# A graph network's second layer: the gathers of the edge sums run beside the scan, the nodes in 14 groups, and the product of the nodes' own features in the edge phase

### What is the reference?

```python
h = jnp.maximum(_layernorm(x, axis=-1), 0.0)          # x after the attention layer
e = jnp.concatenate([h[src], edge_attr_64], axis=1)   # 200000 x 128
e = jax.nn.relu(_bn(e @ W1a + b1a, g1a, be1a)) @ W2a + b2a
s = jax.ops.segment_sum(e, dst, num_segments=12500)   # 12500 x 128
n = jnp.concatenate([h, s], axis=1)
n = jax.nn.relu(_bn(n @ W1b + b1b, g1b, be1b)) @ W2b + b2b
out = x + n                                           # _bn takes mean and variance over all rows
```

### Which lines change?

Node `n` of group `g` now lies in partition `(n - 896 g) / 7`, so that a group holds 896 nodes that follow each other; `counts` and `ends` are brought into that order through DRAM. The sums of a chunk are stored over the first half of that chunk's place in `z_store`, and the gathers read them there. For each group the kernel works out in which chunk its last edge lies, and GpSimd waits in the scan phase for the copy of that chunk plus two; groups 0 to 12 are gathered there, group 13 in the node phase. The gathered rows have a place for all nodes, where `x_sb` and `h_sb` lay; `x` waits in DRAM (`x1_nodes`). The product by `w1b_top` is made in the edge phase, four groups ahead of the first chunk and one ahead of each of the next ten pairs of chunks, and goes through DRAM (`z1_store`). In the node phase VectorE adds it to the product by `w_sum`, straight from the banks.

```diff
+        x1_nodes = dram("x1_nodes", [NP, D])
+        node_counts = dram("node_counts", [NP])
+        z1_store = dram("z1_store", [P, NP])
+        node_ends = dram("node_ends", [NP])
...
-        z_store = dram("z_store", [C, P, CE])
+        z_rows_d = dram("z_rows_d", [C * CE + 1, HID])
+        z_store = z_rows_d[1:C * CE + 1, :].rearrange("(c p k) d -> c p (k d)", p=P, k=J)
         even_table = dram("even_table", [EP // 2, HID])
-        sum_table = dram("sum_table", [EP // 2 + 1, HID])
...
+        nodes = sb("nodes", [P, NC * (2 * D + 1)])
+        x_sb = nodes[:, 0:NC * D].rearrange("p (i d) -> p i d", d=D)
+        h_sb = nodes[:, NC * D:NC * (2 * D + 1)].rearrange("p (i d) -> p i d", d=D + 1)
+        got_sums = nodes[:, 0:NP].rearrange("p (i d) -> p i d", d=HID)
...
+                for table_, tile in ((node_counts, counts), (node_ends, ends)):
+                    sp.dma_start(table_.rearrange("(p i) -> p i", i=NC), tile[:, :]).then_inc(s_byp, 16)
+                sp.wait_ge(s_byp, 32)
+                for table_, tile in ((node_counts, counts), (node_ends, ends)):
+                    sp.dma_start(tile[:, :].rearrange("p (g r) -> p g r", r=G),
+                                 table_.rearrange("(g p r) -> p g r", p=P, r=G),
+                                 allow_slow_non_contiguous=True).then_inc(s_byg, 16)
...
+                sp.dma_start(need, node_ends.rearrange("(g n) -> n g", n=P * G)[P * G - 1:P * G, :],
+                             allow_slow_non_contiguous=True).then_inc(s_byg, 16)
...
+                def load_h(g):
+                    b, n = h_buffer(g)
+                    freed(sp, s_hq, max(0, g - 1) if isinstance(g, int) and g <= AHEAD else g)
+                    sp.dma_start(h_in[b][:, :, 0:D],
+                                 h1_table.rearrange("(g p r) d -> g p r d", p=P, r=G)[g]).then_inc(s_hl[b], 16)
+
+                def store_h(g):
+                    b, n = h_buffer(g)
+                    sp.wait_ge(s_hzc, g + 1)
...
+                load_h(1)
                 load(0, 0, 0)
-                def turn(t):
+                for g in range(AHEAD):
+                    if g + 2 <= AHEAD:
+                        load_h(g + 2)
+                    store_h(g)
+                sp.wait_ge(s_xb, 1)
+                sp.dma_start(x1_nodes.rearrange("(p i) d -> p i d", i=NC), x_sb).then_inc(s_byp, 16)
+                def turn(t, left=0):
                     load(t * 2 + 1, 1, t * Q)
+                    if left:
+                        store_h(t + (AHEAD - 1))
+                        if left > 1:
+                            load_h(t + AHEAD)
                     store(t * 2, 0, t)
                     load(t * 2 + 2, 0, t * Q + Q)
                     store(t * 2 + 1, 1, t)
...
+                def h_part(g, used):
+                    b, n = h_buffer(g)
+                    pe.wait_ge(s_hl[b], n * 17 + 17)
+                    for i in range(G):
+                        last = nc.tensor.transpose(banks[0:WR, i * P:(i + 1) * P], h_in[b][:, i, :], ident[:, :])
+                    last.then_inc(s_hq, 1)
+                    pe.wait_ge(s_hqc, g + 1)
+                    freed(pe, s_hzc, g)
+                    freed(pe, s_zb[1], used)
+                    for k in range(2):
+                        last = nc.tensor.matmul(bank[2 + k][:, 0:H], w1b_top[:, :], h_tr[:, k * H:(k + 1) * H],
+                                                start=True, stop=True)
+                    last.then_inc(s_hz, 1)
+
+                def turn(t, more=False):
+                    if more:
+                        h_part(t + (AHEAD - 1), t * Q)
...
-                in_turns(pe, C // 2, turn)
+                for g in range(AHEAD):
+                    h_part(g, 0)
+                turn(0)
...
+                def h_part(g, following):
+                    b, n = h_buffer(g)
+                    act.wait_ge(s_hq, g + 1)
+                    nc.scalar.copy(h_tr, banks[0:WR, 0:GP]).then_inc(s_hqc, 1)
+                    if following is not None:
+                        count_column(following)
+                    act.wait_ge(s_hz, g + 1)
+                    freed(act, s_hzs[b], n * 16)
+                    nc.scalar.copy(z1_part[b].rearrange("f (k n) -> f k n", k=2),
+                                   banks[:, 2 * B:4 * B].rearrange("f (k n) -> f k n", k=2)[:, :, 0:H]).then_inc(s_hzc, 1)
...
+                def turn(t, left=0):
+                    if left:
+                        h_part(t + (AHEAD - 1), t + AHEAD if left > 1 else None)
...
-                V(nc.vector.tensor_tensor(x_sb[:, :, :], x_sb[:, :, :],
-                                          b2b_rows[:, :].unsqueeze(1).broadcast_to([P, NC, D]), ALU.add))
-
-
+                nc.vector.tensor_tensor(x_sb[:, :, :], x_sb[:, :, :],
+                                        b2b_rows[:, :].unsqueeze(1).broadcast_to([P, NC, D]), ALU.add).then_inc(s_xb, 1)
+
+                dve.wait_ge(s_byg, 48)
+                V(nc.vector.tensor_scalar(need, need, 1.0 / CE, None, ALU.mult))
+                V(nc.vector.tensor_copy(need_i, need))
+                V(nc.vector.tensor_copy(need_tmp, need_i))
+                V(nc.vector.tensor_tensor(need, need_tmp, need, ALU.is_lt))
+                V(nc.vector.tensor_tensor(need, need_tmp, need, ALU.add))
+                V(nc.vector.tensor_scalar(need, need, 1.0, 2.0, ALU.max, ALU.add))
+                V(nc.vector.tensor_copy(need_i, need))
...
+                V(nc.vector.tensor_scalar(empty[:, :], tmp_n[:, :], -1.0, 2.0 / J, ALU.add, ALU.mult))
+                V(nc.vector.tensor_copy(sum_i[:, :], empty[:, :]))
+                V(nc.vector.tensor_copy(ends[:, :], sum_i[:, :]))
+                V(nc.vector.tensor_tensor(empty[:, :], ends[:, :], empty[:, :], ALU.is_gt))
+                V(nc.vector.tensor_tensor(ends[:, :], ends[:, :], empty[:, :], ALU.subtract))
+                V(nc.vector.scalar_tensor_tensor(tmp_n[:, :], ends[:, :], J / 2.0, tmp_n[:, :], ALU.mult, ALU.add))
...
+        s_nrow = [sem(f"s_nrow{k}") for k in range(3)]
+
+        def sum_gathers(g):
+            for i in range(g * G, (g + 1) * G):
+                nc.gpsimd.indirect_dma_start(got_sums[:, i, :], None, z_rows_d,
+                                             bass.IndirectOffsetOnAxis(ap=sum_i[:, i:i + 1], axis=0)
+                                             ).then_inc(s_nrow[max(0, g - (NG - 3))], 16)
...
                 def store_sums(t, k):
                     sp.wait_ge(s_uc, chunk(t, k))
-                    sp.dma_start(sum_table[1:EP // 2 + 1, :].rearrange("(c p k) d -> c p (k d)", p=P, k=J // 2)[t * 4 + k],
-                                 sum_out[k % 2]).then_inc(s_us[k % 2], 16)
+                    sp.dma_start(z_store[t * 4 + k][:, 0:CE // 2], sum_out[k % 2]).then_inc(s_us[k % 2], 16)
...
+                sp.sem_inc(s_uc, 2)
...
+                for g in range(NG - 1):
+                    stored = nc.gpsimd.value_load(need_i[:, g:g + 1], min_val=3, max_val=C + 2)
+                    pool.wait_ge(s_zrs[1], 16 * (C // 2))
+                    pool.wait_ge(s_uc, stored)
+                    sum_gathers(g)
...
+        bn2 = work[:, 4 * GP:4 * GP + 12 * NG]
+        PARTS1 = [(0, 4), (4, 8), (8, 12), (12, NG)]
...
+        def product_banks(b):
+            return banks[:, (4 + 2 * b) * B:(6 + 2 * b) * B].rearrange("f (k n) -> f k n", k=2)[:, :, 0:H]
...
-                for b in range(2):
-                    pool.wait_ge(s_us[b], 16 * (C // 2))
-                for g in range(NG):
-                    b, t = g % 2, g // 2
-                    freed(pool, s_nt[b], t)
-                    for i in range(G):
-                        nc.gpsimd.indirect_dma_start(got_rows[b][:, i, :], None, sum_table,
-                                                     bass.IndirectOffsetOnAxis(ap=sum_i[:, g * G + i:g * G + i + 1], axis=0)
-                                                     ).then_inc(s_nrow[b], 16)
+                sum_gathers(NG - 1)
...
+                    pe.wait_ge(s_ntd, group(t, b))
+                    freed(pe, s_nzc, group_before(t, b, 2))
                     for k in range(2):
-                        nc.tensor.matmul(bank[4 + k][:, 0:H], w_sum[:, :], sums_t[b][:, k * H:(k + 1) * H],
-                                         start=True, stop=False)
-                        last = nc.tensor.matmul(bank[4 + k][:, 0:H], w1b_top[:, :], nodes_t[b][:, k * H:(k + 1) * H],
-                                                start=False, stop=True)
-                    last.then_inc(s_nz[b], 1)
+                        last = nc.tensor.matmul(bank[4 + 2 * b + k][:, 0:H], w_sum[:, :], sums_t[b][:, k * H:(k + 1) * H],
+                                                start=True, stop=True)
+                    last.then_inc(s_nz, 1)
 
                 staggered(pe, NG // 2, transposed, multiplied)
+                pe.wait_ge(s_nzc, NG)
...
-                def laid_out(t, b):
-                    freed(act, s_nt[b], t)
```

(211 more changed lines are left out.)

22 lines of the change are left out of this document (9 added, 13 removed).

### What does the profiler show before the change?

The page is one execution under the profiler, slowest core; times in us unless marked ns, Lnnn a source line. Parts: engine busy times, 40 slices in busy tenths (PEclk is TensorE's granted clock), DMA queues, the critical chain, the costliest instruction groups (busy, mean ns, idle before and its releaser), DMA issues. The chain is left out here.

```text
span 4852.4 us, 51224 instructions
## 1 busy us (share of the span) xinstructions
PE 2718.0 (56%) x13018; PEld 1777.0 (37%) x13018; DVE 2251.1 (46%) x6941; ACT 1625.4 (33%) x3301; POOL 3264.6 (67%) x3445
## 2 busy tenths in 40 slices
PE   4344444444444444305777777777777777566657
PEld 3344334433333444202333333333333333333335
DVE  6666666666666666562222222222222222578842
ACT  4222222223333222222333333333333333466643
POOL 3777777777777777677777777777777777540043
PEclk7666666666666666557888888888888888655567
DMA  3222222222222222224444444444444444699931
GB/s 81 61 57 55 54 53 53 53 53 54 53 53 53 53 53 54 56 47 106 130 130 130 130 134 135 134 132 132 131 130 130 130 130 130 243 364 328 326 140 52
DMA packets 412981, 549.21 MB, mean 113 GB/s; under 512 B 292001, under 2 KB 292834, under 8 KB 387744
## 3 DMA queue, kind: packets, MB, share of 16 engines
q1 hardware_dynamic: 302832, 428.95, 27.2%
q0 software_dynamic: 109824, 120.01, 11.9%
q10 hardware_dynamic: 304, 0.03, 0.0%
HBM read 280.11 MB, written 268.62 MB: 113 GB/s over the span
## 5 line engine op out<-in xcount | busy, mean ns | idle before, releaser
L272 POOL DMA_INDIRECT work<-node_table,idx x1568 | 1484.4, 947 | 540.6 <-issue 464.1
L272 POOL DMA_INDIRECT big<-h_table,idx x1568 | 1482.8, 946 | 494.9 <-issue 472.4
L705 PE MATMUL banks<-tgt_n,big 128*128 128x98 f32 x3136 | 619.2, 388 | 897.9 <-ACT big L570 897.9
L1138 DVE BATCH_NORM_STATS2 work<-banks 128x512 f32 (+1 forms) x392 | 273.8, 698 | 1445.2 <-PE banks L1034 1445.1
L705 PEld LDWEIGHTS banks<-tgt_n,big 128*128 128x128 f32 x3136 | 602.8, 300 | 914.8 <-ACT big L570 914.8
L1087 ACT COPY big<-banks 128x512 f32<-128x512 f32 x392 | 404.7, 1032 | 802.0 <-PE banks L1038 800.1
L1025 PE MATMUL banks<-ident,big 128*128 128x128 f32 x1568 | 280.8, 322 | 655.0 <-DMA big<-h_table,idx 654.6
L654 DVE SCALAR_TENSOR_TENSOR work<-work,expo 128x65 f32<-128x65 f32 x1568 | 453.8, 289 | 75.0 <-ACT work L581 1.7
L1025 PEld LDWEIGHTS banks<-ident,big 128*128 128x128 f32 x1568 | 203.2, 162 | 759.7 <-DMA big<-h_table,idx 641.1
L576 ACT ACTIVATE expo<-expd 128x32 f32<-128x32 f32 x98 | 22.5, 229 | 1364.5 <-DVE expd L642 1364.5
L1034 PE MATMUL banks<-big,w1a 128*128 128x512 f32 x784 | 456.6, 667 | 11.1 <-ACT big L1082 11.1
(11 more groups left out here) (226 smaller groups left out, 3129.0 us busy)
## 6 DMA issues: line engine op xcount, KB each, us to landing
z_store<-big SPq DMA_DIRECT2D x98, 1024.0 KB, 4.1
big<-z_store SPq DMA_DIRECT2D x98, 1024.0 KB
att_sums<-work SPq DMA_DIRECT2D x98, 528.0 KB
even_table<-work SPq DMA_DIRECT2D x98, 512.0 KB, 5.2
sum_table<-work SPq DMA_DIRECT2D x98, 512.0 KB, 4.4
big<-in_edge_attr_dram SPq DMA_DIRECT2D x97, 512.0 KB
work<-node_table,idx POOLq DMA_INDIRECT x1568
big<-h_table,idx POOLq DMA_INDIRECT x1568
```

The lines of the kernel that those rows point to most:

```text
L272: nc.gpsimd.indirect_dma_start(tile, None, table_, bass.IndirectOffsetOnAxis(ap=idx[b][:, i:i + 1], axis=0)).then_inc(signal, 16)
L705: last = nc.tensor.matmul(scores_of(j), hot_t[:, j * P:(j + 1) * P], tgt_n[:, :], start=True, stop=True)
L1138: nc.vector.bn_stats(bn[:, n(q)], bank[2 + q % 2][:, :]).then_inc(s_zb[b], 1)
```

### How fast was the old version?

| | before |
|---|---|
| time, median of 3 | 4856.38 us (4855.40 to 4856.88) |
| the profiled execution: time, span | 4854.16 us, 4852.4 us |
| edge phase | begins at about 2190 us, ends at about 4180 us |
| scan phase | first scan at 4191.95 us, last copy of sums from 4660.14 us, 1.01 us long |
| node phase, with gathers | 4664.99 us to the end of the statistics |
| output stage (the 196 products by `W2b`) | from 4805.57 us, 42.09 us |
| GpSimd busy | 3264.6 us (67%) |
| TensorE, VectorE, ScalarE busy | 2718.0 us (56%), 2251.1 us (46%), 1625.4 us (33%) |

### What happened to the run time?

Run time went down by 1.5%.

| | before | after |
|---|---|---|
| time, median | 4855.89 us (4 runs) | 4782.68 us (4 runs, 4781.14 to 4783.19) |
| ratio | | 0.9849 (0.9831 to 0.9866) |
| the profiled execution: time, span | 4854.16 us, 4852.4 us | 4781.14 us, 4779.4 us |

What follows compares the result with a forecast made beforehand. The sum gathers were taken to set the pace at the kernel's end. Statistics 75 us sooner, less 7 us given back, made 68 us: likeliest 4788 us, range 4772 to 4812.

Steps and rivals of the forecast that it cites:

- The sum gathers: End of the kernel: 98 gathers, 1.25 us each, set the pace, filling about 122 us; 91 move under the scans.
- the short group: Node phase: each group at VectorE's pace, two adds and two statistics, 3.4 us, taken as 3.7 us with hand-overs.
- The pace of a group: Node phase: 3.7 us a group with hand-overs, so 52 us for 14 groups.
- The opening of the node phase: After the scans: group 12's seven gathers end near 4668, so the node block opens some 4 us later, about 4669.
- The filling: Node phase: 5 us of filling on top of the groups' 52 us, putting the statistics at 4726.
- What was to be given back: Losses set against the 75 us: scans nothing, first edge chunks some 5 us, tail of the stores 2 us.
- Scans under contention: Scan phase: scans should lose nothing with gathers beside them; ten chunks took 48 us either way.
- The 5 us at the start of the edge phase: Edge phase: four products and the node store ahead of it may hold back the first chunks by some 5 us.
- The 2 us at the tail: End of the kernel: 2 us added for the tail of the stores.
- The sum: Whole kernel: 75 us sooner less 7 us given back, 68 us in all.
- The strongest case against: Edge phase: product before even chunks holds TensorE up 6 us in ten turns; with other losses 4870 us; slower: 0.02.

### Why was the prediction right?

**What the time came from.** The sum gathers were the path of the node phase. Before, 98 of them, one each 1.25 us, filled 122 us of it; the change issues 91 beside the scans, where GpSimd had nothing to do. Put back into the node phase alone, with the rest of the change kept, they brought the time to 4852.05 us (ratio 0.9992, 0.9983 to 1.0002): without the move of the gathers there is no gain to be measured. That is the main cause of the 73 us, and it was the prediction's.

**What it left unsaid.** Moving the gathers is necessary and not enough. With the gathers moved and the product of the nodes' own features put back into the node phase, the kernel took 4822.64 us: 33 us gained instead of 73. Each group then took 6.03 us, 4.7 us of TensorE and 1.3 us of handing over to ScalarE, and that would have been the next limit (with one pair of product banks, as the kernel before had; with two pairs it was not run). With the product gone too, VectorE's 3.18 us a group set the pace. So the two parts are worth 4 and 33 us alone and 73 us together; 36 us belong to neither. The prediction took the short group for granted when it gave each 3.7 us; it priced what the product costs in the edge phase, and not what taking it out of the node phase is worth.

**The pace of a group: right, a little long.** It was put at 3.7 us with hand-overs, from rows that add up to 3.4 us. It was 3.18 us, since VectorE went from one instruction to the next without a gap and its rows overlap by some 0.1 us each. Over 14 groups that is 7 us less than forecast.

**The opening of the node phase: 7 us too early.** The phase was to open about a microsecond after the seventh gather of the last early group, some 8 us after the last copy of sums; it opened 14.6 us after it. That gather's row ended at 4666.05 us, and VectorE began at 4673.90 us, 7.85 us later; the two other kernels that gathered this group in the scan phase (the product put back, VectorE's wait moved) show the same 7.85 us. With this one group gathered later, the phase opened 3.1 us after the last copy, as before the change, and the kernel took 4770.78 us. So the early gather of that group, which the prediction counted as one of the 91 that were saved, costs 12 us: it starts one copy before the end and can only prolong a phase that everybody waits for. The row of a gather is not the gather: a row is 0.94 us long, and this group's gathers landed 2.4 to 3.4 us after their issue. This accords with the Trainium skill, Perfetto Trace Analysis, section "DMA Instruction — SWDGE (GPSIMD)": the profile's end of such an instruction is where the descriptors are written, not where the data has been moved. The transfers issued from 4657 to 4668 us, in the kernel after the change (count, median us from issue to landing):

```profile
z_rows_d<-work SPq DMA_DIRECT2D x2, 512.0 KB, 2.8
nodes<-z_rows_d,sum_i POOLq DMA_INDIRECT x7, 2.5
```

The last of the seven, issued at 4665.11 us, took 2.4 us and so had landed near 4667.5 us, and no transfer moved data from then until the phase had opened. The landing thus accounts for 1.5 us of the 7.85 us. What fills the other 6.4 us no run here tells apart.

**The filling: mis-sized.** 5 us were given to it. From the opening to the statistics it was 55.7 us, 11.2 us more than 14 times 3.18. VectorE stood 6.5 us in front of the second group's sum, waiting for a load of the stored product that only a later add needs. With that wait moved behind the sum, the kernel took 4776.33 us, 6.4 us less. TensorE's first four product passes also took 3.00 us at a granted clock of 0.50, the lower level of 1.2 GHz, against 1.52 us for the last group at 1.00. Ahead of the first transposes of the phase it had been idle for 17 us, and 6 us again ahead of the second group's; but it stood at 0.50 in the scan phase too, where it was busy 284.6 of 470.0 us. The two levels are those of the Trainium skill, TensorE: Matmul & The Clock Gate, section "What's actually happening", half and full by how busy the engine was lately; that the lower one came after idle time here agrees with it.

**What was to be given back: nothing was.** Scans under contention were forecast to lose nothing, and the scan phase took 469.2 us before and after, although the share of the DMA engines rose from 0.91 to 0.96 (4400 to 4640 us). The 5 us at the start of the edge phase did not come: TensorE finished the four products ahead of the first chunk at 2217.0 us and began that chunk there, against 2215.78 us before, and the gathers behind it kept their step of 1.25 us. The 2 us at the tail did not come either; the last stage became 1.3 us shorter.

**The sum.** Stage by stage, forecast and measured: the opening +4.7 and +11.5 us, the node phase up to its statistics -80 and -81.3 us (filling 6 us too short, pace 7 us too long), everything ahead of the scans +5 and -1.9 us, the last stage +2 and -1.3 us; in all -68 and -73.0 us in the profiled executions. The errors cancelled down to 5 us, and that much of the closeness is luck. The 1.9 us ahead of the scans are no more than the scatter: four kernels with the same code up to there began the last step of the edge statistics between 4165.94 and 4170.71 us, and the kernel before at 4167.54 us. The strongest case against, TensorE held up in each pair of chunks by the extra product, was wrong: TensorE had the idle time, and a kernel without that product in the edge phase came to that step at 4166.98 us, within the same scatter.

### What carries over to other kernels?

When a chain is taken off the path, price the next one before summing up: here the gathers' move alone was worth 33 us, and 73 us only with the group's work cut from 6.0 to 3.2 us. Work that is moved beside a phase which ends for all engines at once must not start near its end: seven gathers started one step too early cost 12 us, and would have been free in the next phase. An engine that works in order should meet each wait just ahead of the instruction that needs it.

### What was not expected of the hardware?

A gather of 128 rows held GpSimd for 944 ns on average in the node phase before the change (DMA share 0.17). Of the 98 sum gathers after it, 91 of them beside the scans (DMA share 0.92, 4331 to 4660 us), half were no longer than 945 ns, the mean was 1133 ns and the longest 1.87 us. In the same phase a scan kept its median of 2.34 us. From issue to landing the gathers beside the scans took 2.4 to 7.9 us, with a median of 5.7 us.

From the end of GpSimd's last gather row to VectorE's first instruction of the next phase it was 7.85 us in all three kernels that gathered up to the end of a phase; where the last gather lay 13 us back, the phase opened 3.1 us after the last copy.

In the last stage after the change (4730 to 4776 us) TensorE was busy 42.05 of 46.00 us at a granted clock of 0.50, the lower level; in the node phase just before (4690 to 4729 us) it was busy 28.87 of 39.00 us at 1.00. No run here shows why.
